# One weight transfer, octet 0's layer 2 moved forward, a shorter key prefetch and a joined last stage in an attention-pooling kernel

### Which function is being tuned?

```python
# B, T, E = 2048, 200, 64; W1 is 256x80, W2 80x40, W3 40x1
q = broadcast(query[:, None, :], keys.shape)
din = concatenate([q, keys, q - keys, q * keys], -1)
h = relu(din @ W1 + b1)
h = relu(h @ W2 + b2)
scores = (h @ W3 + b3).transpose(0, 2, 1)
scores = where(arange(T) < seq_len[:, None, None], scores, -2.0**32 + 1)
out = (softmax(scores, -1) @ keys).squeeze(1)
return concatenate([out, query], -1)
```

### Which lines change?

Four input transfers and the lengths become two (`first` now holds 645 columns of 128 float32, 330 KB, and `rest`). The padded tail weights of layer 2 are made on the chip by two ScalarE copies. The bias matmuls stand ahead of octet 0's heads, and octet 0's layer 2 ahead of octet 1's heads. A key block is asked for when the heads three octets before it are done, no longer five. Layer 2 of the last two octets runs back to back, in separate banks; the inverse sums are cut into three bfloat16 pieces and spread in bfloat16, and the first two late groups are turned together, ahead of the last layer 3.

```diff
-WARM_UPS = (512, 512, 256)
-KEYS_AHEAD = 6
+WARM_UP, WARM_UPS = 256, 3
+KEYS_AHEAD = 4
 ...
             sp.dma_start(w[:], first).then_inc(first_in, 16)
-            load_keys(0)
-            sp.dma_start(q[:], second).then_inc(second_in, 16)
-            load_keys(1)
-            sp.dma_start(w2[:], third).then_inc(third_in, 16)
-            load_keys(2)
+            for g in range(3):
+                load_keys(g)
             sp.dma_start(c[:], rest).then_inc(rest_in, 16)
-            sp.dma_start(len_i[:], lengths).then_inc(lengths_in, 16)
 ...
+            def layer2_bank(g, p):
+                if g < LAST:
+                    return bank_of(p)
+                return (head_ps, side_ps)[p % 2][:, p // 2]
 ...
+            def inverses_out():
+                pe.wait_ge(share_ready, 2)
+                pe.wait_ge(inv_cut, 2)
                 for o in range(MOST):
+                    for c in range(2):
+                        for r in range(2):
+                            half = slice(HALF * r, HALF * (r + 1))
+                            for s in range(SIDES):
+                                last = nc.tensor.matmul(
+                                    inverses_of(r, c, o)[HALF * s:HALF * (s + 1)], half_share[half, o, c, s],
+                                    inv_pieces[half], start=False, stop=True, skip_group_check=True)
                 last.then_inc(inv_done, 1)
 ...
-            for step in range(OCTETS):
+            for _ in range(WARM_UPS):
+                warm_up()
+            biases()
+            warm_up()
+
+            for step in range(LAST):
                 layer1_heads(step)
-                if step == 0:
-                    biases()
-                if step >= 1:
+                if step >= 2:
                     layer2_heads(step - 1)
                     layer2_tails(step - 1)
                 if SHARE_LAG <= step < SHARE_LAG + SHARED:
                     share_out(step - SHARE_LAG)
-                if step < LAST:
-                    if step >= 2:
-                        layer3(step - 2)
-                    layer1_tails(step)
-                else:
-                    layer1_tails(step)
+                if step >= 2:
                     layer3(step - 2)
+                layer1_tails(step)
+                if step == 0:
+                    layer2_heads(0)
+                    layer2_tails(0)
+            layer1_heads(LAST)
+            layer3(LAST - 2)
+            pe.wait_ge(tail_ready, LAST)
+            layer1_tails(LAST)
+            layer2_heads(LAST - 1)
+            inverses_out()
             layer2_heads(LAST)
-            inverses_out(0)
+            layer2_tails(LAST - 1)
             layer2_tails(LAST)
-            inverses_out(1)
             layer3(LAST - 1)
             turn_exponentials(GROUPS - 3)
+            turn_exponentials(GROUPS - 2)
             layer3(LAST)
-            turn_exponentials(GROUPS - 2)
 ...
# ScalarE
             for step in range(OCTETS):
-                if step >= 2:
+                if step >= 3:
                     layer2_out(step - 2)
                 if step >= 1:
                     tails_out(step - 1)
+                if step == 1:
+                    layer2_out(0)
                 heads(step)
 ...
# VectorE
             nc.vector.tensor_tensor(w_key[:], w1_k, w1_diff, ALU.subtract).then_inc(w1_ready, 1)
+            nc.vector.tensor_tensor(w_query[:], w1_q, w1_diff, ALU.add).then_inc(w1_ready, 1)
 ...
```

More of the change, by code:

```diff
@@ L39 @@
 ROWS_AT = LAST - 4
-W1_AT, EARLY_AT = 0, 3 * WCOLS
-FIRST = EARLY_AT + FIRST_OWN * PAIRS
-W1_Q_AT, BIAS_AT = 0, WCOLS
+W1_AT, BIAS_AT = 0, 4 * WCOLS
 QUERY_AT = BIAS_AT + 3
-SECOND = QUERY_AT + OCTETS * PAIRS
-W2_AT, W2T_AT = 0, H2_PAD
-THIRD = W2T_AT + SIDES * H2_PAD
+W2_AT = QUERY_AT + OCTETS * PAIRS
+W2T_AT = W2_AT + H2_PAD
+SIDE_AT = W2T_AT + H2_PAD
+FIRST = SIDE_AT + SIDES
 W3_AT = 0
@@ L50, with build @@
 PICK_AT = IOTA_AT + T
-PIECE_AT = PICK_AT + MOST * SIDES
+PIECE_AT = PICK_AT + MOST * 2 * SIDES
 TURN_AT = PIECE_AT + MOST * SIDES + 2
-REST = TURN_AT + PAIRS * MOST * SIDES
-def build(nc, keys_t, key_rows, first, second, third, rest, lengths, pooled_out, late_out, query_out):
+LENGTHS_AT = TURN_AT + PAIRS * MOST * SIDES
+REST = LENGTHS_AT + GROUPS
+def build(nc, keys_t, key_rows, first, rest, pooled_out, late_out, query_out):
     ctx = ExitStack()
@@ L70, in build @@
         w = sbuf("w", [128, FIRST])
-        q = sbuf("q", [128, SECOND])
-        w2 = sbuf("w2", [128, THIRD])
+        w2_tail = sbuf("w2_tail", [128, SIDES, H2_PAD])
         c = sbuf("c", [128, REST])
-        idle = sbuf("idle", [128, 512])
+        idle = sbuf("idle", [128, WARM_UP])
         no_use = sbuf("no_use", [128, 1])
@@ L94, in build @@
         pieces = sbuf("pieces", [128, T], BF16)
-        share = sbuf("share", [128, MOST, SIDES, E])
+        inv_rest = sbuf("inv_rest", [128, GROUPS - LATE])
+        inv_pieces = sbuf("inv_pieces", [128, GROUPS - LATE], BF16)
+        half_share = sbuf("half_share", [128, MOST, 2, SIDES, E], BF16)
         share_pieces = sbuf("share_pieces", [128, MOST, SIDES, E], BF16)
@@ L101, in build @@
         pooled_late = sbuf("pooled_late", [128, LATE, MOST * SIDES * E])
[L103 to L109, removed]
+        w1_k, w1_diff, w1_prod, w1_q = (w[:, W1_AT + n * WCOLS:W1_AT + (n + 1) * WCOLS] for n in range(4))
+        b1_head, b1_tail, b2_col = (w[:, BIAS_AT + n:BIAS_AT + n + 1] for n in range(3))
+        q_all = w[:, QUERY_AT:W2_AT].rearrange("p (g n) -> p g n", g=OCTETS)
+        w2_head, w2t_in = w[:, W2_AT:W2T_AT], w[:, W2T_AT:SIDE_AT]
+        of_side = w[:, SIDE_AT:FIRST]
         w3 = c[:, W3_AT:IOTA_AT].rearrange("p (o j) -> p o j", o=MOST)
         iota = c[:, IOTA_AT:PICK_AT]
-        ident = c[:, PICK_AT:PIECE_AT].rearrange("p (o s) -> p o s", o=MOST)
+        half_signs = c[:, PICK_AT:PIECE_AT].rearrange("p (o c s) -> p o c s", o=MOST, c=2)
         signs = c[:, PIECE_AT:TURN_AT - 2].rearrange("p (o s) -> p o s", o=MOST)
         less_high, last_piece = c[:, TURN_AT - 2:TURN_AT - 1], c[:, TURN_AT - 1:TURN_AT]
-        turn = c[:, TURN_AT:REST]
+        turn = c[:, TURN_AT:LENGTHS_AT]
         head_ps = psum("head_ps", [128, SIDES, 512])
-        tail_ps = psum("tail_ps", [128, 512])
+        side_ps = psum("side_ps", [128, 2, 512])
         pair_ps = psum("pair_ps", [128, PAIRS, 512])
-        out_ps = psum("out_ps", [128, 512])
-        first_in, second_in, third_in, rest_in, lengths_in = (
-            sem(n) for n in ("first_in", "second_in", "third_in", "rest_in", "lengths_in"))
+        tail_ps, out_ps = side_ps[:, 0], side_ps[:, 1]
+        first_in, rest_in = sem("first_in"), sem("rest_in")
         key_in = [sem(f"key_in{g}") for g in range(OCTETS)]
@@ L127, in build @@
         w1_ready = sem("w1_ready")
+        w2_ready = sem("w2_ready")
         bias_done = sem("bias_done")
@@ L145, in build @@
         inv_ready = sem("inv_ready")
+        inv_cut = sem("inv_cut")
         inv_done = sem("inv_done")
@@ L195, in shared, with scores_of, inverses_of @@
             return bank_of(p)[:, SHARED_AT:SHARED_AT + T]
-        def inverses_of(p, o):
-            at = GROUPS * (MOST * (p // 2) + o)
-            return head_ps[:, p % 2, at:at + GROUPS - LATE]
+        def layer2_bank(g, p):
+            if g < LAST:
+                return bank_of(p)
+            return (head_ps, side_ps)[p % 2][:, p // 2]
+        def scores_of(k):
+            return pair_ps[:, 0] if k == GROUPS - 1 else out_ps
+        SPREAD = 2 * MOST * (GROUPS - LATE)
+        def inverses_of(r, c, o):
+            at = T + (GROUPS - LATE) * (MOST * c + o)
+            return pair_ps[:, 2 + r, at:at + GROUPS - LATE]
         def high(x):
@@ L208, in late, with turn_columns @@
             return k - (GROUPS - LATE)
-        def turn_bank(n):
-            return (tail_ps, pair_ps[:, 3], tail_ps)[n]
+        PLACES = T // PART * PAIRS * MOST * SIDES
+        def turn_columns(n):
+            return tail_ps[:, 0:PLACES] if n == LATE - 1 else pair_ps[:, 1, PLACES * n:PLACES * (n + 1)]
         def late_columns(o):
@@ L219, in late_bank @@
         def late_bank(n, o=0):
-            return pair_ps[:, n + o]
+            return pair_ps[:, 2 + o] if n == LATE - 1 else head_ps[:, n]
         block = ctx.enter_context(nc.Block())
@@ L278, in lengths_to_float @@
             def lengths_to_float():
-                pool.wait_ge(lengths_in, 16)
-                nc.gpsimd.tensor_copy(len_f[:], len_i[:]).then_inc(len_ready, 1)
+                pool.wait_ge(rest_in, 16)
+                nc.gpsimd.tensor_copy(len_f[:], c[:, LENGTHS_AT:REST].bitcast(INT32)).then_inc(len_ready, 1)
             def shares():
@@ L300, in _ @@
                 own_weights(g)
-                if g == FIRST_OWN + 2:
-                    nc.gpsimd.memset(turned[:], 0.0).then_inc(turned_zero, 1)
-                if g == FIRST_OWN + 3:
+                if g == FIRST_OWN + 1:
                     lengths_to_float()
                     mask(0)
```

(94 more changed lines are left out.)

54 lines of the change are left out of this document (15 added, 39 removed).

### What did one profiled run look like?

How to read it: one execution, slowest core, us unless ns; L and a number is a source line. 1 busy time by engine, 2 the same in 40 slices (tenths; PEclk the granted TensorE clock), 3 DMA queues, 4 the chain that set the end, 5 groups by cost and what they waited for, 6 DMA issues and landing times.

```text
span 110.5 us, 5187 instructions; the slowest of 8 cores (109.4 to 110.5 us)
## 1 busy us (share of the span) xinstructions
PE 104.7 (95%) x2046; PEld 66.5 (60%) x2046; DVE 83.3 (75%) x368; ACT 83.3 (75%) x229; POOL 71.7 (65%) x84
## 2 busy tenths in 40 slices
PE   4969997999999999999999999999999999999991
PEld 2336664666556666666666666666666665665860
DVE  1453225778998888998888898888888988877451
ACT  5036875979697979899797979797979889695451
POOL 0029999989896959595959778695959598000000
PEclk9999999999999999999999999999999999999999
DMA  3899997556444344445455444444443566640023
GB/s 83 205 277 260 310 322 226 149 148 159 120 125 139 122 125 141 140 147 150 155 148 154 151 153 137 115 126 117 142 141 133 142 196 208 205 177 10 0 71 97
DMA packets 6546, 16.93 MB, mean 153 GB/s; under 512 B 974, under 2 KB 2126, under 8 KB 6222
## 3 DMA queue, kind: packets, MB, share of 16 engines
q1 hardware_dynamic: 6522, 16.60, 50.8%
HBM read 16.09 MB, written 0.51 MB: 150 GB/s over the span
## 4 chain that ended last, share of the span: by engine, by line
PE 87%; DMA 6%; DVE 3%; issue 1%; SPq 1%
PE head_ps L345 23%; PE pair_ps L379 20%; PE pair_ps L387 15%; PE out_ps L401 13%; PE tail_ps L353 9%; DMA keys<-keys_t 6%; PE pair_ps L449 3%; PE pair_ps L414 2%; DVE product L654 1%; DVE pieces L637 1%; PE head_ps L428 1%; DVE rest_of L630 1%; SPq L231 0%; SPq L227 0%; PE tail_ps L441 0%
## 5 line engine op out<-in xcount | busy, mean ns | idle before, releaser
L654 DVE CUSTOM_DVE_ANT_0 product<-pair_ps,keys 128x200 f32<-128x200 f32 x104 | 31.8, 363 | 7.4 <-PE pair_ps L414 7.4
L269 POOL TENSOR_TENSOR w_scaled<-w,q 128x384 f32<-128x384 f32 x30 | 24.9, 830 | 19.1 <-DVE pieces L637 11.7
L274 POOL TENSOR_TENSOR w_own<-w_scaled,w_key 128x384 f32<-128x384 f32 x30 | 30.5, 1016 | 2.4
L520 ACT ACTIVATE h<-pair_ps,q 128x200 f32<-128x200 f32 x60 | 22.4, 424 | 11.6 <-PE pair_ps L387 11.6
L345 PE MATMUL head_ps<-keys,w_own 64*64 64x200 f32 x496 | 28.5, 342 | 1.6 <-DMA keys<-keys_t 0.9
L379 PE MATMUL pair_ps<-h,w 64*64 64x200 f32 x512 | 27.9, 330 | 0.1
L608 DVE TENSOR_SCALAR h<-head_ps,head_bias 128x200 f32<-128x200 f32 x62 | 23.4, 419 | 5.7 <-PE head_ps L345 5.6
L503 ACT ACTIVATE h<-head_ps,head_bias 128x200 f32<-128x200 f32 x62 | 23.2, 425 | 3.6 <-PE head_ps L345 1.6
L345 PEld LDWEIGHTS head_ps<-keys,w_own 64*64 64x64 f32 x496 | 16.0, 132 | 12.9 <-issue 10.1
L379 PEld LDWEIGHTS pair_ps<-h,w 64*64 64x64 f32 x512 | 19.5, 132 | 3.0 <-issue 0.7
L387 PE MATMUL pair_ps<-tails,w 32*128 32x200 f32 x256 | 20.0, 380 | 0.0
(11 more groups left out here) (57 smaller groups left out, 66.1 us busy)
## 6 DMA issues: line engine op xcount, KB each, us to landing
keys<-keys_t SPq DMA_DIRECT2D x32, 400.0 KB, 3.7
rows<-key_rows SPq DMA_DIRECT2D x3, 800.0 KB
late_out<-pooled_late SPq DMA_DIRECT2D x2, 128.0 KB, 2.0
w<-first SPq DMA_DIRECT2D x1, 148.0 KB, 2.4
c<-rest SPq DMA_DIRECT2D x1, 145.0 KB, 6.9
late_out<-pooled_late SPq DMA_DIRECT2D x2, 64.0 KB, 1.6
q<-second SPq DMA_DIRECT2D x1, 113.5 KB, 4.6
w<-third SPq DMA_DIRECT2D x1, 96.0 KB, 5.8
```

The lines of the kernel that those rows point to most:

```text
L269: nc.gpsimd.tensor_tensor(w_scaled[:], w1_prod[:, None, :].broadcast_to(shape), q_all[:, g, :, None].broadcast_to(shape), ALU.mult).then_i ...
L274: nc.gpsimd.tensor_tensor(w_own[:, g % OWN_SLOTS], w_scaled[:], w_key[:, None, :].broadcast_to(shape), ALU.add).then_inc(own_step, 1)
L520: nc.scalar.activation(h2[:, g % H2_SLOTS, p], bank_of(p)[:, 0:T], ACT.Relu, bias=b2_col).then_inc(h2_ready, 1)
L654: last = nc.vector.tensor_tensor_reduce(out=product[:, g % 2, p], in0=shared(p), in1=keys[:, g, p], scale=1.0, scalar=0.0, op0=ALU.mult, o ...
```

### What were the times without the change?

| | |
|---|---|
| median of 3 runs (lowest, highest) | 115.02 us (112.1, 126.98) |
| the profiled execution: its time, its span | 112.38 us, 110.5 us |
| TensorE busy | 104.7 us, 95% |
| VectorE, ScalarE, GpSimd busy | 83.3, 83.3, 71.7 us |
| granted TensorE clock, all cores | 0.998 to 1.000 |
| one relu of a head column, ScalarE (L503) | 425 ns |
| a key block, issue to landing, median | 3.7 us |
| first transfer, issue to landing | 2.4 us |

### What did the forecast say?

TensorE, busy for 95% of the span, was taken to set the pace, with gains only at the ends: 0.4 us at the start plus 0.3 at the end, 0.7 off 112.38, gives 111.7 us, range 110.2 to 114.2.

### What happened to the run time?

Change in run time: +1.2%.

| | before | after |
|---|---|---|
| median of 20 runs | 113.24 us (111.89 to 126.98) | 114.90 us (112.86 to 121.11) |
| ratio after / before | | 1.0121, 95% interval 1.0084 to 1.0158 |
| the profiled execution: time, span of its slowest core | 112.38, 110.5 us | 115.26, 113.4 us |
| octet 0's heads start, mean of 8 cores | 5.96 us | 6.42 us |
| cores on which octet 0's 16 head matmuls take over 1.4 us | 1 | 4 |

The kernel became slower by 1.2%, about 1.4 us. The ratio compares undisturbed executions with each other, so it isn't the ratio of the two medians. The rows on octets are read from the traces of all cores. They say where the time lies: octet 2's heads are 1.6 us later on the mean core and 2.8 us later on the latest one, and all that follows is 0.4 us shorter.

A forecast was written before the change was run, and what follows sets the result against it.

The forecast's parts named there:

- where octet 2's heads start: Start of the kernel: octet 2's heads at about 10.5 us against 10.95 before, which wins 0.4 us.
- The pace: Start of the kernel, TensorE: two weight sums of 0.26 us, four own weights 1.0, octet 0's heads 0.84.
- Where octet 0 starts: Start: first transfer lands at 3.85 us in place of 3.15; weight sums and own weights follow, then octet 0's heads.
- The line of waits: After octet 0's heads: relus 0.75 us, layer 2 1.23, its output 1.24, octet 1's relus 0.75, handovers 0.3.
- the idle stretch that the move was to fill: Ahead of octet 1's heads: taking octet 0's layer 2 there is worth 1.23 us if nothing else bound.
- that the shorter prefetch costs nothing: Key loads: a block is asked for some 7.8 us ahead and lands in a median of 3.7, so no cost.
- the last stage: End of the kernel: inverse matmuls lose perhaps 0.5 of 0.8 us, 0.15 us softmax latency is exposed; net 0.3 us.

### Why was the prediction wrong?

**The outcome.** Forecast was 111.7 us, 0.7 us faster; measured was a median of 114.90 us and 1.2% slower than before (ratio 1.0121, interval 1.0084 to 1.0158). The main cause is the shortened warm-ups: the change puts only three warm-up matmuls ahead of its one weight transfer. With five in place of three and nothing else altered, the ratio to the kernel before fell to 0.9991 (0.9951 to 1.0032) and, on a second chip, 0.9987 (0.9951 to 1.0023), where the changed kernel itself had a median of 115.30 us against 112.76 with five (and 112.91 for the kernel before). 1.0121 against 0.9987 is 1.3%, or 1.5 us: more than the whole loss. In the traces it shows in two places. With three warm-ups, over at 4.12 us while the weights land at 3.5 to 4.5 us, four of eight cores took 1.61 us for the sixteen matmuls of octet 0's heads, and two of these as long for its layer 2; with five, every core took 0.91 us. That brought octet 2's heads on the latest core from 14.44 to 13.10 us, and on the second chip from 14.69 to 12.94. And stops of TensorE in the last stage, for which the profile shows no cause, were gone: from octet 31's heads to the end the mean core took 11.71 us in place of 12.42, and on the second chip 11.72 in place of 12.67. That the warm-ups cost the time is shown; why they changed the stops at the end is not.

**The step that failed: where octet 2's heads start.** The prediction had them at 10.5 us, 0.4 earlier than before. They start at 12.67 on the mean core, 1.6 later than before (11.04). Three terms of that sum failed.

*The pace.* The prediction took every matmul at its duration of before and never asked what the new warm-ups would leave TensorE doing while it waits. The trace before had the hint: 1,280 warm-up columns that kept TensorE busy from 1.46 to 5.3 us or later, on five of eight cores right up to octet 0's heads; the diff cut this to 768 ahead of the wait for the weights. On the four slow cores octet 2's heads are 1.4 to 3.4 us later than before. The Trainium skill, "TensorE: Matmul & The Clock Gate", Part 1, says that the default state is throttled and activity releases it, between 1.2 and 2.4 GHz; the durations agree (1.61 against 0.91 us, 1.8 times). The granted clock read full on all four slow cores of the changed kernel's first profile; on a core of its second that had already run at full pace it read 0.50 from 8 to 10 us, while the same matmuls took 1.34 to 1.59 us. The same part of the Trainium skill says that one kernel can show a different number of slow matmuls from run to run; here four cores of eight were slow in the changed kernel's two profiles, and six of eight in the one with the longer key prefetch.

*Where octet 0 starts.* The prediction had the weights land at 3.85 us (measured 4.01 on the mean of eight cores, so that was right) and octet 0's heads 1.5 us later, at 5.4. They start at 6.42; even in the kernel before it was 5.96. The sum followed the weights alone and left out the landing of key block 0, for which TensorE waited 1.1 us on core 0 and 0.3 us on core 1, and TensorE's own work, since all four slow cores went from their last, slow warm-up straight to the heads. That the key block is later because it is now asked for behind 322 KB of weights in place of 148 is likely but wasn't tried.

*The line of waits.* The prediction saw that ScalarE does octet 0's layer-2 output ahead of octet 1's relus, and sized the way from octet 0's heads to octet 2's at 5.1 us; the cores that kept their pace took 5.56. Most of the difference is octet 0's layer 2, put at 1.23 us as one link of a running chain; standing alone it took 1.50 us (8.81 to 10.31 on core 0). Starting 1.0 later and taking 0.45 more turned a gain of 0.4 us into a loss of 0.1 to 1.6 us on these cores. More than that, the idle stretch that the move was to fill was itself going away: before, TensorE waited 0.4 to 1.2 us for key block 1 on six of eight cores. With the old order and five warm-ups it did so on two, and the way took 4.0 us on the mean core, with octet 2's heads at 10.98. So the new order costs some 1.6 us at octet 2's heads, and not all of it reaches the end, as the kernels that start octet 2 earlier took longer from there: from octet 2's to octet 31's heads five warm-ups took 86.03 us, the same with the old order 86.37, the kernel before 86.77. In the time, the old order and the longer key prefetch added to the five warm-ups gave 0.9888 of the kernel before (0.9839 to 0.9938) against 0.9987, about 1.1 us. The prefetch was put back in the same run, and the 0.9888 rests on four of 12 executions, so the size is rough.

**Wrong: that the shorter prefetch costs nothing.** The key block of octet 31 is asked for two steps later, and the first of the three parts of the second load of keys, which stands behind it in the same queue, one step later (87.09 us against 84.05 on one core); the prediction looked at the key blocks alone. With the start repaired (five warm-ups and the old order) and the prefetch left short, five of eight cores stood still for 0.7 to 1.6 us in the last pooling and the ratio was 0.9973 (0.9905 to 1.0042); with the old prefetch of six octets back the standstill was gone on all cores of both profiles, and the ratios were 0.9914 and 0.9888. The changed kernel itself has such stops of 0.4 to 1.2 us on one core of its first profile and three of its second, the slowest core of each among them. Yet the longer prefetch alone left it at a median of 115.48 us, and five warm-ups took the stops away with the prefetch short, so it isn't the main cause.

**Right in size: the last stage.** Forecast was 0.3 us. The inverse matmuls, taken for 0.8 us of which 0.5 would go, went from 1.2 us busy to 0.3, and a new wait of 0.5 us, which the sum didn't have, came ahead of octet 30's layer 3. From octet 31's heads to the end the kernel before took 12.03 to 12.15 us on seven cores, and the changed kernel with five warm-ups 11.64 to 11.77 on all sixteen of its two profiles: 0.4 us. Both terms were off, in opposite directions, so that their sum came out near is luck. In the changed kernel as it was the stops ate this gain (12.42).

**What stays open.** The kernel before with its warm-ups cut to 768 columns ran octet 0's heads at 1.61 us on six cores and was not slower (ratio 0.9994, 0.9941 to 1.0047), on a chip where the unchanged kernel was itself 1.5 us slower than elsewhere. So the slow pace alone doesn't always show in the time, and why not there wasn't found. In the changed kernel it stands in one line with the relus and layer 2 of octet 0, which is a reason to expect more of it, but that was only argued. What decides which core is slow is open too: the length of the wait for the weights doesn't (one core waited 0.88 us and kept its pace, one waited 0.17 us and lost it). And 0.7 us of what five warm-ups win on the mean core, on the second chip 0.95 us, lie in the last stage, where stops of unknown cause vanished; no run isolates them.

### What carries over to other kernels?

When a change makes the first real matmul later or the warm-ups shorter, look at whether TensorE is busy without a gap up to it, and compare the durations of equal matmuls between cores; the granted clock read full on cores that were slow from the start. A move into an idle stretch is worth what is left of that stretch after the other parts of the same change. Moving work into idle time ahead of a transfer helps only if what depends on it, on every engine, isn't thereby put in front of the next octet. A prefetch distance also sets when every transfer behind it in the same queue is asked for: check the last one in the queue, not only the blocks.

### What did the runs show of the hardware?

- The granted clock read 1.00 in stretches in which the same sixteen 64x200 float32 matmuls took 1.61 us on one core and 0.91 us on another of the same execution. On four cores of other profiles that had run at full pace first, it read 0.50 for most of a slow stretch.
- The slow pace can come back before any real work: in one run core 2 had its last warm-up at full pace (0.70 us), waited 1.65 us for key block 0, and then took 1.51 us for octet 0's heads, with the granted clock at 0.50 from 8.5 to 10.5 us.
- Kernels of nearly the same instructions had stops of TensorE of 0.2 to 1.6 us put down to "issue", at different places; in the profile of the five warm-ups on either chip there was none on any core. No run isolates them.
